# A macaron block on one core: loads and products of the tail moved ahead, and x kept in SBUF through the projection

## The edit

In the projection, `b_x` goes: x is read in place from `X`, nothing is reloaded, and `b_ex` moves to a place of its own (that of the later `PL`). ScalarE no longer waits there for the x store; VectorE waits for it before it clears `X1`. The waits for the four slots' stores move to SyncE, slot 0 before the turns, the others at the start of turn 1.

In the tail, `WO` is loaded in four parts from the last whole turn on, and the chunks 0 to 2 of groups 0, 1 and 2 from the steps after; group 1 of x follows. Group 2's chunks 0 to 2 are multiplied after those of groups 0 and 1, in the banks of group 1, whose partial result VectorE first adds to x. The last chunk is loaded in two parts: its first 112 rows by SyncE, the last 16 rows by ScalarE after the last `att_n` store, which ScalarE now issues. The last chunk is multiplied in the order 0, 2, 1, then all of group 3. x is loaded by SyncE between the other loads.

```diff
-OUT_AT = RAW_AT + 2 * D + CW + 3 * CW
+EX_AT = HH_AT - 1024 + 256
+OUT_AT = RAW_AT + 2 * D + CW + (NI + 3) * CW
...
-        b_x = X[:, 0:2 * GT, :].rearrange("p (a t) d -> p a t d", t=GT)
-        b_ex = X1
+        b_ex = sbuf(early, "b_ex", [P, G, 2, GW], F32R)
+        WO = tuple(slices[0:2])
+        ot = (tuple(slices[2:4]), tuple(XAH[:, n, :].rearrange("p (c n) -> p c n", c=DC) for n in (2, 3)), (XTH, XTL), OT3)
...
         def project_sync(sp):
-            sp.wait_ge(sa["stored"], 16 * G)
-            for g in range(2, G):
-                sp.wait_ge(sb["normed"], GT * (g - 1))
-                sp.dma_start(b_x[:, g % 2, :, :], x_mid[GT * g:GT * (g + 1)].rearrange("t p d -> p t d")
-                             ).then_inc(x_in[g % 2], 16)
...
+            dve.wait_ge(sb["normed"], NT)
+            dve.wait_ge(sa["stored"], 16 * G)
             for n in range(NSLOT):
-                slot_stored(dve, n)
                 nc.vector.memset(X1[ROPE:96, n, :, :].bitcast(F32), 0.0).then_inc(m["x_zero"], 1)
...
-            act.wait_ge(sa["stored"], 16 * G)
...
+        def load_last(eng, g, q0, q1):
+
+            eng.wait_ge(ot_in[g], 32)
             for e in range(2):
+                eng.dma_start(ot[g][e][q0:q1, AHEAD, :].bitcast(F32),
+                              att_n[e, P * AHEAD + q0:P * AHEAD + q1, GW * g:GW * (g + 1)]).then_inc(ot_in[g], 16)
...
+            if isinstance(i, int) and i == TURNS - 1 and k >= 5:
+                sp.wait_ge(m["q_ps"], UNITS - 3 + k // 7)
+                n = k - 5
+                load_wo(sp, n // 2, n % 2 * 2, n % 2 * 2 + 2)
+            if tail(i, k, 0):
+                sp.wait_ge(m["q_ps"], UNITS - 1)
+                load_wo(sp, 1, 2, 4)
+                sp.wait_ge(o["settled"], 16 * (AHEAD * 32 // 4))
+                load_ot(sp, 0, 0)
             if tail(i, k, 1):
                 sp.wait_ge(m["q_ps"], UNITS)
-                for e in range(2):
-                    sp.dma_start(WO[e][:, :].bitcast(F32), wo_s[e]).then_inc(o["wo_in"], 16)
-                sp.wait_ge(o["settled"], 16 * (AHEAD * 32 // 4))
-                for g in range(2):
-                    load_ot(sp, g, 0, AHEAD, ot_in[g])
+                for g, e in ((0, 1), (1, 0), (1, 1)):
+                    load_ot(sp, g, e)
...
+            if tail(i, k, 3):
+                sp.wait_ge(m["vst"], UNITS * 2)
+                for e in range(2):
+                    load_ot(sp, 2, e)
+                load_x(sp, 1)
...
             if tail(i, k, 4):
-                out_early(pe, 1)
+                pe.wait_ge(ot_in[1], 32)
+                pe.wait_ge(m["exps"], 2 * UNITS)
+                out_early(pe, 1, range(GT))
+                pe.wait_ge(m["pv_out"], UNITS // 2)
+                out_early(pe, 0, range(GT - 1, GT))
+                pe.wait_ge(ot_in[2], 32)
+                out_early(pe, 2, range(GT))
...
         def out_sync(sp):
-            load_pieces(sp, sc, ctodo, craw_in, 0, 2)
-            store_settled(sp, TURNS + 1)
-            sp.wait_ge(o["settled"], 16 * TURNS)
-            for g in range(2):
-                sp.wait_ge(ot_in[g], 32)
-                load_ot(sp, g, AHEAD, DC, ot_in[g])
-            for g in range(2, G):
-                load_ot(sp, g, 0, DC, ot_in[g])
+            sp.wait_ge(o["settled"], 16 * (TURNS - 1))
+            load_last(sp, 0, 0, LAST)
+            load_last(sp, 2, 0, LAST)
+            sp.wait_ge(m["p_low"], 2 * UNITS)
+            load_x(sp, 0)
+            load_pieces(sp, sc, ctodo, craw_in, 0, 1)
+            load_last(sp, 1, 0, LAST)
+            load_x(sp, 2)
+            load_pieces(sp, sc, ctodo, craw_in, 1, 2)
+            for e in range(2):
+                load_ot(sp, 3, e)
+            load_x(sp, 3)
+            load_last(sp, 3, 0, LAST)
             load_pieces(sp, sc, ctodo, craw_in, 2, None)
...
         def out_pe(pe):
-            for g in range(2):
-                pe.wait_ge(ot_in[g], 64)
+            for g in (0, 2, 1):
+                pe.wait_ge(ot_in[g], 96)
                 for t in range(GT):
-                    out_part(g, t, DC - 1).then_inc(sc["products"], 1)
-            for g in range(2, G):
...
+                    if g == 1:
+                        pe.wait_ge(sc["residual"], t + 1)
+                    out_part(g, t, AHEAD, LAST_BANK[g], g == 1, True).then_inc(sc["products"], 1)
...
         def out_act(act):
             act.sem_inc(sc["high"], NT)
-            act.wait_ge(m["pv"], UNITS // 2)
-            for g in range(G):
-                act.dma_start(X[:, GT * g:GT * (g + 1), :], x_mid[GT * g:GT * (g + 1)].rearrange("t p d -> p t d")
-                              ).then_inc(cx_in[g], 16)
+            store_settled(act, TURNS + 1)
+            act.wait_ge(o["settled"], 16 * TURNS)
+            for g in (0, 2, 1, 3):
+                load_last(act, g, LAST, P)
...
         def out_dve(dve):
...
+            dve.wait_ge(cx_in[1], 16)
+            for t in range(GT):
+                dve.wait_ge(o["early"], t + 1)
+                add(1, t, EARLY_BANK[1], o["early_out"])
+            add_projection(0, 0)
             dve.wait_ge(sc["residual"], GT)
             moments(dve, sc, 0, [X[:, t, :] for t in range(GT)])
+            add_projection(1, 2)
             offsets(dve, sc, 0)
```

More of the change, by code:

```diff
@@ L31 @@
 HH_AT = RAW_AT + 2 * D + CW + 2 * NI * CW + 2 * DC * GW
-WD_AT = HH_AT + 2 * GW
-OUT_AT = RAW_AT + 2 * D + CW + 3 * CW
-OUT2_AT = OUT_AT + NI * CW
+EX_AT = HH_AT - 1024 + 256
+WD_AT = EX_AT - 4096
+OUT_AT = RAW_AT + 2 * D + CW + (NI + 3) * CW
 TC = 8
@@ L161, in build @@
         early.close()
+        early = ExitStack()
+        sbuf(early, "e_skip4", [P, EX_AT], F32)
+        b_ex = sbuf(early, "b_ex", [P, G, 2, GW], F32R)
+        early.close()
         late = ExitStack()
         sbuf(late, "l_skip", [P, OUT_AT], F32)
-        WO = tuple(sbuf(late, f"WO{e}", [P, DC * D], F32R) for e in range(2))
-        ot = [tuple(sbuf(late, f"OT{g}{e}", [P, DC, GW], F32R) for e in range(2)) for g in range(2)]
+        OT3 = tuple(sbuf(late, f"OT3{e}", [P, DC, GW], F32R) for e in range(2))
         late.close()
[L167 to L171, removed]
-        b_x = X[:, 0:2 * GT, :].rearrange("p (a t) d -> p a t d", t=GT)
+        slices = [XAL[:, :, GW * n:GW * (n + 1)] for n in range(G)]
+        WO = tuple(slices[0:2])
+        ot = (tuple(slices[2:4]), tuple(XAH[:, n, :].rearrange("p (c n) -> p c n", c=DC) for n in (2, 3)), (XTH, XTL), OT3)
         b_kt = X2[:, 0, 0, :]
@@ L575, in build @@
         wos = dict((n, sem("wo_" + n)) for n in ("loaded", "split", "stored"))
-        x_in = [sem(f"x_in{n}") for n in range(2)]
         ex_stored = [sem(f"ex_stored{n}") for n in range(4)]
@@ L758, in x_moments @@
             def x_moments(g):
-                if g >= 2:
-                    dve.wait_ge(x_in[g % 2], 16)
-                moments(dve, sb, g, [b_x[:, g % 2, t, :] for t in range(GT)])
+                moments(dve, sb, g, [X[:, GT * g + t, :] for t in range(GT)])
             def x_offsets(g):
@@ L816, in project_dve @@
                     if n < GT and g + 3 < G:
-                        if n == 0:
-                            dve.wait_ge(x_in[(g + 3) % 2], 16)
-                        tile_stats(sb, n, b_x[:, (g + 3) % 2, n, :])
+                        tile_stats(sb, n, X[:, GT * (g + 3) + n, :])
                     if n == GT and g + 3 < G:
@@ L836, in x_normalise @@
             def x_normalise(n):
-                normalise(act, sb, n, n // GT, n % GT, b_x[:, n // GT % 2, n % GT, :], b_xn[:, n % 2, :], n >= 2)
+                normalise(act, sb, n, n // GT, n % GT, X[:, n, :], b_xn[:, n % 2, :], n >= 2)
             def x_high(n):
@@ L995, in build, with load_wo, load_ot, load_x @@
         AHEAD = DC - 1
-        o = dict((n, sem("o_" + n)) for n in ("terms_in", "recip", "sums", "quotients", "settled", "wo_in"))
+        o = dict((n, sem("o_" + n)) for n in ("terms_in", "recip", "sums", "quotients", "settled", "wo_in", "early",
+                                             "early_out"))
         ot_in = [sem(f"o_ot_in{g}") for g in range(G)]
-        def load_ot(sp, g, c0, c1, signal):
-            for e in range(2):
-                sp.dma_start(ot[g][e][:, c0:c1, :].bitcast(F32), att_n[e, P * c0:P * c1, GW * g:GW * (g + 1)].rearrange(
-                    "(c p) n -> p c n", p=P)).then_inc(signal, 16)
+        def load_wo(sp, e, c0, c1):
+            sp.dma_start(WO[e][:, c0:c1, :].bitcast(F32), wo_s[e, :, D * c0:D * c1].rearrange("p (c n) -> p c n", n=D)
+                         ).then_inc(o["wo_in"], 16)
+        def load_ot(sp, g, e):
+            sp.dma_start(ot[g][e][:, 0:AHEAD, :].bitcast(F32), att_n[e, 0:P * AHEAD, GW * g:GW * (g + 1)].rearrange(
+                "(c p) n -> p c n", p=P)).then_inc(ot_in[g], 16)
+        def load_last(eng, g, q0, q1):
+            eng.wait_ge(ot_in[g], 32)
+            for e in range(2):
+                eng.dma_start(ot[g][e][q0:q1, AHEAD, :].bitcast(F32),
```

(93 more changed lines are left out.)

## The program it belongs to

```python
x = x + 0.5 * L0_ffn(layernorm(x))     # linear + bias + low-rank update
x = x + L0_attn(layernorm(x))          # linear with a block-masked weight
x = x + 0.5 * L0_ffn(layernorm(x))
x = x + 0.5 * L1_ffn(layernorm(x))     # first FFN: 512 -> 2 x 1376, silu gate, -> 512
x = x + L1_attn(layernorm(x))          # below
x = x + 0.5 * L1_ffn(layernorm(x))     # second FFN

def L1_attn(x):                        # x (8, 256, 512), 128 heads, HEAD_DIM 4, ROPE 64
    c_q, c_kv = x @ Wq_down, x @ Wkv_down
    q_c, q_r = heads(c_q @ Wq_up), heads(x @ Wq_rope)
    k_c, v_c, k_r = heads(c_kv @ Wk_up), heads(c_kv @ Wv_up), x @ Wk_rope
    scores = (einsum('bqhd,bkhd->bhqk', q_c, k_c) + einsum('bqhd,bkd->bhqk', q_r, k_r)) / 68 ** 0.5
    out = einsum('bhqk,bkhd->bqhd', softmax(scores), v_c)
    return out.reshape(b, s, 512) @ Wo
```

## The kernel as it stood

| | |
|---|---|
| time, median of 3 (lowest, highest) | 2717.61 us (2717.07, 2718.01) |
| the profiled execution, its span | 2718.16 us, 2716.4 us |
| TensorE matmul busy | 2634.3 us, 97% of the span |
| VectorE, ScalarE, GpSimd busy | 58%, 59%, 61% |
| the chain that ended last | TensorE 73%, DMA 2%, ScalarE, GpSimd, VectorE 1% each |
| granted TensorE clock, mean | 0.987 |
| DMA moved | 224.93 MB, mean 83 GB/s |
| GB/s in slices 34 and 35 of 40 (2241 to 2377 us) | 203, 165 |

### One profiled run, no edit

The page is one execution under the profiler, slowest core; times in us unless marked ns, Lnnn a source line. Parts: engine busy times, 40 slices in busy tenths (PEclk is TensorE's granted clock), DMA queues, the critical chain, the costliest instruction groups (busy, mean ns, idle before and its releaser), DMA issues.

```text
span 2716.4 us, 54299 instructions
## 1 busy us (share of the span) xinstructions
PE 2634.3 (97%) x16052; PEld 2138.6 (79%) x16052; DVE 1572.8 (58%) x2757; ACT 1610.6 (59%) x1984; POOL 1647.0 (61%) x1452
## 2 busy tenths in 40 slices
PE   7999999988999999999999999999999995999999
PEld 5878888865788888888888888888888884788887
DVE  7772223165677777777777777777777772322222
ACT  3331222155888888888888888888888883121221
POOL 2442000011899999999999999999999985610000
PEclk9999999998999999999999999999999998999999
DMA  3212000045333433333433333333334336510000
GB/s 136 58 52 72 16 15 7 9 157 178 87 87 96 101 88 97 97 88 95 100 93 97 95 93 96 94 95 97 88 96 101 88 94 203 165 33 0 15 16 16
DMA packets 121160, 224.93 MB, mean 83 GB/s; under 512 B 23441, under 2 KB 50065, under 8 KB 120466
## 3 DMA queue, kind: packets, MB, share of 16 engines
q1 hardware_dynamic: 118994, 220.04, 29.9%
q10 hardware_dynamic: 2112, 4.19, 0.4%
HBM read 103.55 MB, written 52.43 MB: 57 GB/s over the span
## 4 chain that ended last, share of the span: by engine, by line
PE 73%; DMA 2%; ACT 1%; POOL 1%; DVE 1%; issue 1%; SPq 0%; ACTq 0%; POOLq 0%; DVEq 0%
PE psum L54 14%; PE psum L55 13%; PE psum L56 13%; PE psum L1235 9%; PE psum L1298 9%; PE psum L1297 9%; PE psum L1270 5%; PE psum L1279 1%; POOL PL L1158 1%; DMA exq<-X 1%; DMA XTL<-att_n 0%; DMA att<-OSB 0%; DMA b_xn<-att 0%; PE psum L360 0%; PE psum L942 0%
## 5 line engine op out<-in xcount | busy, mean ns | idle before, releaser
L1158 POOL TENSOR_TENSOR PL<-PB,PH 128x1024 f16<-128x1024 f32 x512 | 1088.5, 2145 | 80.5 <-ACT PH L1316 80.4
L1336 DVE TENSOR_REDUCE MXS<-psum 128x2 f32<-128x512 f32 x1024 | 656.8, 682 | 32.2 <-PE psum L1235 6.1
L1316 ACT CAST PH<-PB 128x1024 f16<-128x1024 f32 x512 | 535.9, 1047 | 44.0
L1312 ACT ACTIVATE PB<-psum 128x1024 f32<-128x1024 f32 x512 | 523.0, 1021 | 10.9 <-POOL PL L1158 2.6
L54 PE MATMUL psum<-XAH,WRH 128*128 128x512 f32 x1024 | 412.5, 403 | 1.0 <-ACT VA L903 0.7
L1298 PE MATMUL psum<-X,K 128*128 128x512 f32 x1024 | 407.8, 398 | 0.0
L1297 PE MATMUL psum<-X,K 89*128 89x512 f32 x1024 | 406.2, 397 | 1.6 <-DVE NM L1355 1.6
L55 PE MATMUL psum<-XAH,WRL 128*128 128x512 f32 x1024 | 403.8, 394 | 0.0
L56 PE MATMUL psum<-XAL,WRH 128*128 128x512 f32 x1024 | 403.5, 394 | 0.0
L495 ACT ACTIVATE SG<-psum 128x512 f32<-128x512 f32 x88 | 52.6, 598 | 515.4 <-PE psum L56 515.4
L1235 PE MATMUL psum<-K,X 72*128 72x256 f32 x2048 | 348.9, 293 | 3.9 <-ACT X L1326 3.8
(11 more groups left out here) (135 smaller groups left out, 4143.5 us busy)
## 6 DMA issues: line engine op xcount, KB each, us to landing
X<-X SPq DMA_DIRECT2D x256, 256.0 KB, 3.3
RAW<-in_ffw SPq DMA_DIRECT2D x44, 384.0 KB, 3.1
WRAW<-in_wrope SPq DMA_DIRECT2D x64, 256.0 KB, 3.4
att<-OSB SPq DMA_DIRECT2D x128, 128.0 KB
b_xn<-att SPq DMA_DIRECT2D x32, 512.0 KB, 5.1
exq<-X SPq DMA_DIRECT2D x16, 512.0 KB, 4.2
exk<-X SPq DMA_DIRECT2D x16, 512.0 KB, 3.8
K<-exk SPq DMA_DIRECT2D x256, 32.0 KB
```

Source lines behind the costliest of these rows:

```text
L1158: nc.gpsimd.tensor_tensor(PL[:, k % G, half_at], PB[:, b, :], PH[:, k % G, half_at], ALU.subtract).then_inc(m["p_low"], 1)
L1312: nc.scalar.activation(PB[:, b, :], ST[b], ACT.Exp, scale=SC).then_inc(m["exps"], 1)
L1316: nc.scalar.copy(PH[:, slot, 1024 * b:1024 * (b + 1)], PB[:, b, :]).then_inc(m["p_high"], 1)
L1336: nc.vector.tensor_reduce(MXS[:, (k - 1) % 2, 2 * j:2 * j + 2], MX[j % 2].rearrange("p (q n) -> p q n", q=2), AXX, ALU.max).then_inc(m["ma ...
```

## Forecast, written ahead of the run

The prediction took a chain of transfers to bound the kernel where the change acts. From 2717.6 us it subtracted 18 for the tail and 3 for the projection, giving 2696.6; it predicted 2696.5 us, range 2690 to 2707.

## Timing with the edit

About level: a run takes 0.44% less time than it did.

The changed kernel takes 2706.85 us (median of 6 runs, 2703.64 to 2708.91), the kernel before 2717.97 us (6 runs, 2717.07 to 2719.92): ratio 0.9956, 95% interval 0.9946 to 0.9966. That is 11.1 us less where 21 were forecast. The profiled execution took 2706.82 us, its span is 2704.6 us.

What follows compares the result with a forecast made beforehand.

Steps and rivals of the forecast that it cites:

- 36 products moved ahead, smaller last loads: Tail, last store to second FFN: products into idle wait (8.3 us), only 16 rows loaded late; about 28 us for 40.4.
- last value product earlier: Tail, before the early products: 3.20 us looks like a late WO or OT load; loading both earlier saves 3 us.
- x out of the way of the store of the last sums and their reload: Tail: 4 MB of x no longer run against these two transfers; 4 of their 17.8 us come back.
- the last store of the attention output beside heavy loads: Tail: the `att_n` store (2.15 us before) now meets heavy loads and loses 1 us.
- projection without the reload of x: Projection: the reload costs 5.46 us on the chain, but exchange slots and their stores stay, so 3 us saved.
- ways to a slower kernel: Tail: queued WO and group loads delay score rows, late small loads crawl behind 7 MB; 2725 us, chance of slower 0.02.
- Loading the output weights in the last turn: Tail: WO and OT loaded earlier remove the 3.20 us before the early products; last value product 3 us sooner.
- Splitting the last chunk into 112 and 16 rows: Tail: only 16 rows depend on the last store; eight small loads take 3 to 4 us to the first pair, not 5.2.

Runs made afterwards that it cites:

- six variants: Six edits of the changed kernel, each undoing or altering one part: 2713.27, 2710.44, 2705.12, 2704.77, 2706.64 and 2705.18 us.
- the variant where the other queue had drained: Changed kernel with the four x loads put back on ScalarE's queue right behind the last value products: 2705.12 us, ratio to the kernel before 0.9966.

## Looking back

### Why the prediction was right in direction and near the edge of its range

The forecast was 2696.5 us, range 2690 to 2707; measured were 2706.85 us. The main cause of the gain was foreseen, half of the size was not there: 11.1 us and not 21. That the result lies inside the range, by 0.15 us, is luck: single runs went from 2703.64 to 2708.91 us.

The terms of the forecast, and what the two traces show for each (us; their spans differ by 11.8):

| term | forecast | measured |
|---|---|---|
| 36 products moved ahead, smaller last loads: from the landing of the last store of the attention output to the second FFN | 12 less | 9.0 less |
| last value product earlier | 3 less | 2.2 less |
| x out of the way of the store of the last sums and their reload | 4 less | 6.9 less |
| the last store of the attention output beside heavy loads | 1 more | 6.4 more |
| projection without the reload of x | 3 less | 0.2 less |
| not in the forecast: attention, second FFN, start of the program | | 0.4 less, 1.6 less, 2.1 more |

**The main cause.** Before, TensorE idled 19.4 us in the tail for the last rows of the attention output while 120 products were still to do; the change does 36 of them, group 2's first three chunks, inside that idle time. With these products alone put back behind the wait the kernel took 2713.27 us: 6.4 of the 11.1 us gone, and TensorE's waits for loads there grew from 9.7 to 18.1 us, about the 8.2 us of 36 products at 0.23 us. From the first product of the last chunk to the second FFN the time fell from 35.25 to 25.60 us. The whole stretch from the landing of the last store gave 9.0 us and not 12: the small loads took 5.8 us and not 3 to 4, and the rest 25.6 us and not 24.3. The forecast took 5 us for what the rest holds beside products, mainly normalising and transposing, but its own figures for the kernel before leave 7.8 us (40.4 less 27.4 of products and 5.2 of loads); part of it is that the first products after the wait ran at half the clock.

**The step that failed: 1 us for the last store of the attention output.** This is the last 256 KB store of `att_n`, on which the last rows wait. The prediction gave 1 us for it meeting heavy loads, and 3 to 4 us for the small loads of the last 16 rows. Measured: the store went from 2.15 to 8.51 us (+6.4), the largest miss of the table, and from its landing to the first product it took 5.79 us, more than the 5.17 us of the large loads before. The loads of x, weights and group 3 had been put ahead of it or beside it and filled the DMA engines with 345 to 350 GB/s. With those loads held back until the store had landed, it took 2.19 us on the same queue. But that kernel took 2710.44 us, since group 3 then came 8.4 us late: the mis-sized term can't simply be won back. The prediction had named this danger among its ways to a slower kernel (late small loads of some 10 us each behind 7 MB of others, which would eat the whole gain); it came in part, in the store more than in the loads.

**Upstream, more than forecast, and worth less.** Forecast were 3 us from an earlier last value product and 4 us from taking x out of the way of the sums' store and reload. Measured: 2.2 us, and 3.2 and 3.7 us up to the issue of the reload and from there to the issue of the last store. The 2.2 us are one trace's: with the early weight loads in place the stretch up to the last store of the sums took 24.7 to 28.2 us in the six traces that have them, against 29.6 before. With the x loads back in their old place, store and reload took 8.70 and 8.33 us again and the kernel 2705.12 us, no slower that could be measured: what the chain's first transfers gain, its later ones pay. Of 9.1 us gained up to the issue of the last store, 7.0 were given back up to the first product of the last chunk.

**Loading the output weights in the last turn.** The idle time of 3.2 us before the early products was read as a late load, and loading the weights earlier counted as 3 us. The wait went, but a stall of 2.6 us appeared before the last unit's maxima. The copy of the last unit's queries, which they need, now landed in 6.1 us and not 3.0, behind the weights in SyncE's queue. With these loads alone put back late it landed in 2.9 us, the stall was gone, and the kernel took 2706.64 us, not to be told from the changed kernel's 2706.85. In the changed kernel's trace TensorE ran at the lower clock for 11 us behind the stall (granted 0.50); other traces with the stall did not (see the last section), so this cost is not shown to be the stall's.

**The projection, 3 us forecast, 0.2 measured.** The reload of x stood in the chain of waits with 5.46 us. But VectorE had waited only 1.0 us for it; without the reload the store of q that follows it in the chain began 1.3 us earlier in the stage (30.6 us and not 31.9) and then took 5.1 us and not 4.1. The stores of q and k through four slots (3.1 to 5.2 us each in the changed kernel) hold both kernels up: ScalarE waits 11.8 us for them before and 11.3 us now. With the reload put back alone the kernel took 2704.77 us and its ratio to the kernel before was 0.9956, that of the change itself.

**Splitting the last chunk into 112 and 16 rows** was counted as part of the shorter last load. With the chunk loaded whole behind the store the kernel took 2705.18 us, no slower that could be measured: beside full DMA engines 32 KB landed in 5.1 to 6.0 us and 256 KB in 6.4 to 7.6.

**Not forecast:** 1.57 us less in the second FFN, which in this trace begins at a granted clock of 1.00 (2.4 GHz) where it began at 0.89. It is not shown to be the change's doing: of the six variants' traces two have it (370.5 us to the end) and four don't (371.9 to 372.1 us; 372.0 before). The 2.15 us against it at the start of the program are in code that the change leaves alone, where the traces of the changed kernel and its variants spread from 556.55 to 559.07 us. Differences of under 2 to 3 us between single traces decide nothing here, nor does the order of the variants between 2704.8 and 2706.9 us.

### What to carry to other kernels

Work that is ready and can be moved into an idle wait is worth about its own length: here 6.4 us for 8.2 us of products, the one part whose gain a run by itself confirmed. A load moved ahead isn't free because it leaves the critical path: ask which short transfer on that path it will now run beside, and count microseconds for it, not tenths. A step in the chain of waits shows where time was last held, not what its removal gives: look at the idle time of the engine that waited (1.0 us here, for a step of 5.46), and at what else ends at about the same moment.

### What the runs showed of the hardware

- A 256 KB store to DRAM took 2.2 us with the DMA engines to itself and 8.5 us beside engines full with another queue's loads. A 32 KB load took 5.1 to 6.0 us there, and 1.8 us in the variant where the other queue had drained (100 GB/s). Behind the reload of the sums 6.9 MB of loads were issued; some 5.5 MB of them were still to move when the store was issued (estimate, from their sizes and the 168 and 267 GB/s of the 9 us before it), some 16 us at 345 GB/s, so the other queue's transfers don't wait for all of it. The Trainium skill, "DMA: Bandwidth & Descriptors", section "Queues, rings and completion order", says that each DMA engine takes turns between queues packet by packet; the trace agrees in that the store didn't wait for the whole backlog, though an even share would add only some 0.7 us to 256 KB (estimate from 350 GB/s), and 6.3 were measured. The same section says that a transfer's semaphore increment lands only after every earlier write of that DMA engine, across its queues; that would fit 32 KB landing nearly as late as 256 KB, but no run here isolates it.
- After a long wait TensorE's first products ran at 1.2 GHz: after the waits of 6.2 and 19.4 us the last chunk's products came every 0.43 us and not every 0.23, for 4.3 and 5.3 us. What follows a short stall is less regular. In the changed kernel and its variants, over the 11.2 us that begin 3.1 us after the issue of the last copy of queries, the granted clock was 0.50 after stalls of 1.4 and 2.6 us before the last maxima, 0.51 after 3.4 us, 0.85 after 2.1 us (two traces) and 1.00 after 1.7 us. With the low clock the stretch up to the last store of the sums took 27.4 to 28.2 us, with the higher one 24.7 to 25.7 us: some 2 to 3 us that the length of the stall alone doesn't foretell.
